# First graph layer of a fused GNN kernel: features times weights first, adjacency second

**Trace summary.** One profiled execution on the slowest core, in us unless ns is written; L12 is line 12 of the kernel. 1 busy time (PEld: TensorE's weight loads), 2 busy tenths in 40 slices (PEclk: granted clock), 3 DMA queues, 4 the chain that ended last, 5 costly groups with the idle time before them and its releaser, 6 DMA issues.

```text
span 1805.1 us, 38954 instructions
## 1 busy us (share of the span) xinstructions
PE 1737.3 (96%) x13632; PEld 1637.6 (91%) x13632; DVE 1679.3 (93%) x3602; ACT 1421.7 (79%) x3849; POOL 1317.4 (73%) x1813
## 2 busy tenths in 40 slices
PE   6899999999999999999999999999999999999994
PEld 6799999999999999999999999999999999999983
DVE  3689999999999999999999999999999999999985
ACT  3688888888888888888888888888888888888872
POOL 3577787777777777777787777777778777777763
PEclk8899999999999999999999999999999999999996
DMA  5000000000000000000000000000000000000000
GB/s 166 7 13 25 13 25 25 13 25 25 13 25 25 13 24 25 13 25 25 14 24 25 19 19 25 25 13 25 25 13 24 25 13 25 25 13 13 13 13 18
DMA packets 40834, 41.96 MB, mean 23 GB/s; under 512 B 2752, under 2 KB 40384, under 8 KB 40640
## 3 DMA queue, kind: packets, MB, share of 16 engines
q1 hardware_dynamic: 40640, 39.47, 7.3%
HBM read 22.69 MB, written 16.78 MB: 22 GB/s over the span
## 4 chain that ended last, share of the span: by engine, by line
PE 90%; DVE 6%; ACT 2%; issue 1%; POOL 1%; DMA 0%; DVEq 0%; SPq 0%; POOLq 0%
PE bank L260 26%; PE bank L262 25%; PE bank L261 25%; DVE x L887 4%; PE bank L398 3%; PE bank L378 2%; PE bank L455 2%; PE bank L452 2%; PE bank L500 2%; PE bank L464 2%; PE bank L425 1%; PE bank L387 1%; PE bank L299 0%; PE bank L323 0%; PE bank L363 0%
## 5 line engine op out<-in xcount | busy, mean ns | idle before, releaser
L1114 POOL TENSOR_TENSOR h_lo<-hv,h_hi 128x512 fp32r<-128x512 f32 x256 | 339.6, 1327 | 231.1 <-ACT h_hi L610 231.0
L260 PE MATMUL bank<-y_hi,w_hi 128*128 128x256 f32 x1024 | 299.9, 293 | 0.0
L260 PE MATMUL bank<-wo_hi,h_hi 128*128 128x258 f32 x1024 | 295.9, 289 | 0.5 <-POOL h_lo L1114 0.5
L262 PE MATMUL bank<-wo_hi,h_lo 128*128 128x258 f32 x1024 | 290.1, 283 | 0.0
L261 PE MATMUL bank<-wo_lo,h_hi 128*128 128x258 f32 x1024 | 287.9, 281 | 0.0
L261 PE MATMUL bank<-y_lo,w_hi 128*128 128x256 f32 x1024 | 287.2, 281 | 0.0
L262 PE MATMUL bank<-y_hi,w_lo 128*128 128x256 f32 x1024 | 286.6, 280 | 0.0
L604 ACT ACTIVATE elu<-bank 128x512 f32<-128x512 f32 x256 | 152.1, 594 | 70.5 <-PE bank L262 67.7
L260 PEld LDWEIGHTS bank<-y_hi,w_hi 128*128 128x128 f32 x1024 | 193.4, 189 | 7.6 <-issue 0.3
L706 ACT ACTIVATE att<-att,nm 128x128 f32<-128x128 f32 x512 | 198.5, 396 | 0.3 <-DVE nm L964 0.3
L261 PEld LDWEIGHTS bank<-wo_lo,h_hi 128*128 128x128 f32 x1024 | 194.8, 190 | 2.5
(11 more groups left out here) (165 smaller groups left out, 6267.0 us busy)
## 6 DMA issues: line engine op xcount, KB each, us to landing
x_in<-in_x SPq DMA_DIRECT2D x64, 256.0 KB, 3.0
out_x<-out_sb SPq DMA_DIRECT2D x64, 256.0 KB, 3.3
x1b<-in_w_heads_t SPq DMA_DIRECT2D x1, 1024.0 KB, 7.9
heads_in<-in_w_heads SPq DMA_DIRECT2D x1, 1024.0 KB, 8.5
hv<-in_w_t SPq DMA_DIRECT2D x1, 512.0 KB, 6.2
hv<-in_w_out_t SPq DMA_DIRECT2D x1, 512.0 KB, 5.0
out_sb<-in_w_out_t SPq DMA_DIRECT2D x1, 512.0 KB, 5.9
elu<-in_w SPq DMA_DIRECT2D x2, 256.0 KB, 8.0
```

Source lines behind the costliest of these rows:

```text
L260: nc.tensor.matmul(ps, a_hi, b_hi, start=start, stop=False)
L262: return nc.tensor.matmul(ps, a_lo, b_hi, start=False, stop=stop)
L1114: nc.gpsimd.tensor_tensor(h_lo[:, hc].rearrange("p c b n -> p c (b n)"), hv[:, h % 2], plain(h_hi[:, hc]).rearrange("p c b n -> p c (b n)" ...
```

**Old kernel.**

| what | us |
|---|---|
| median of three executions | 1809.95 (1806.81 to 1810.08) |
| profiled execution | 1806.87, its span 1805.1 |
| one step in the steady part (904.62 to 931.48 in the chain) | 26.87 |
| TensorE matmul busy, 800 to 1100 us | 297.65 of 300, clock 1.00 |
| VectorE busy, same stretch | 291.50 |
| ScalarE busy, same stretch | 246.50 |
| GpSimd busy, same stretch | 229.40 |
| DMA share, same stretch | 0.07 |

**Reference program.**

```python
Wi, Wj = W[:, :256], W[:, 256:]            # W is 256 x 512
mi = einsum('bkd,od->bko', x, Wi)
mj = einsum('bkd,od->bko', x, Wj)
deg = a.sum(axis=1)
out = deg[None, :, None] * (mi + b) + einsum('ij,bjo->bio', a, mj)
x = layernorm(x + out)                     # first layer
x = layernorm(x + second_layer(x, adj))    # four attention heads, an output head, a two-product FFN
```

**Change tried.** x is also given transposed (`x_t`), and its high and low parts are now those of the transposed x. The m products multiply each graph's transposed x with both weight halves side by side, 512 columns. The half for the neighbours (mj) is split into high and low parts, 256 columns; the other half (mi) is multiplied by the degree and added to x on VectorE. The b products multiply the adjacency with the mj of both graphs at once, 512 columns. The m products stand where the ax products stood in each engine's order, and all b products stand where those of graph 0 stood.

```diff
-            def ax_products(p, b):
+            def m_products(p, b):
...
                 for c in range(C):
-                    last = triple(bank[AX_BANK[b]][:, c * 2 * N:(c + 1) * 2 * N],
-                                  x_hi[:, i, b, c * P:(c + 1) * P], x_lo[:, i, b, c * P:(c + 1) * P],
-                                  ad_hi[:, :], ad_lo[:, :], c == 0, c == C - 1)
-                last.then_inc(S["ax"], 1)
+                    k = slice(W0 + 2 * c, W0 + 2 * c + 2)
+                    last = triple(bank[M_BANK[b]][:, :], xt_hi[:, i, b, c], xt_lo[:, i, b, c],
+                                  w_hi[:, k].rearrange("p s o -> p (s o)"), w_lo[:, k].rearrange("p s o -> p (s o)"),
+                                  c == 0, c == C - 1)
+                last.then_inc(S["m"], 1)
...
-            def b_products(p, b):
+            def b_products(p):
...
-                for k in range(2 * C):
-                    side, c = k // C, k % C
-                    cols = slice(N, 2 * N) if side == 0 else slice(0, N)
-                    last = triple(bank[B_BANK][:, b * F:(b + 1) * F], ax_hi[:, b, c, cols], ax_lo[:, b, c, cols],
-                                  w_hi[:, W0 + k], w_lo[:, W0 + k], k == 0, k == 2 * C - 1)
-                last.then_inc(S["b"], 1)
+                after(pe, S["mj_hi"], p, 2)
+                after(pe, S["mj_lo"], p, 2)
+                triple(bank[B_BANK][:, :], at_hi[:, :], at_lo[:, :], mj_hi[:, :, :].rearrange("p b o -> p (b o)"),
+                       mj_lo[:, :, :].rearrange("p b o -> p (b o)"), True, True).then_inc(S["b"], 1)
...
                 h_products(t.back(3), 1)
                 s2_transposes(t.back(4))
                 d1_products(t.back(5))
-                b_products(t.back(1), 0)
+                b_products(t.back(1))
 
                 after(pe, S["h_v"], t.back(3), 4, 1)
                 z2_products(t.back(4))
-                b_products(t.back(1), 1)
 
                 after(pe, S["lm1"], t.back(2), 2, 1)
                 h_products(t.back(3), 2)
...
                 after(pe, S["h_v"], t.back(3), 4, 3)
-                ax_products(t, 0)
+                m_products(t, 0)
                 pt_transposes(t.back(2), 0)
                 c_transposes(t.back(1))
                 pt2_transposes(t.back(4))
 
                 after(pe, S["yv"], t.back(5))
                 pt_transposes(t.back(2), 1)
-                ax_products(t, 1)
+                m_products(t, 1)
...
-            def ax_low(p, b):
-                if p.there():
-                    after(dve, S["ax_hi"], p, 2, b + 1)
-                    nc.vector.tensor_tensor(ax_lo[:, b].rearrange("p c n -> p (c n)"), bank[AX_BANK[b]][:, :],
-                                            plain(ax_hi[:, b].rearrange("p c n -> p (c n)")),
-                                            ALU.subtract).then_inc(S["ax_lo"], 1)
+            def mj_low(p, b):
+                if p.there():
+                    after(dve, S["mj_hi"], p, 2, b + 1)
+                    nc.vector.tensor_tensor(mj_lo[:, b], bank[M_BANK[b]][:, F:2 * F], plain(mj_hi[:, b]),
+                                            ALU.subtract).then_inc(S["mj_lo"], 1)
+                    if b == 0:
+                        after(dve, S["x_db"], p)
+                    part = x_in[:, p.slot(4), b]
+                    nc.vector.scalar_tensor_tensor(out=part, in0=bank[M_BANK[b]][:, 0:F], scalar=deg[:, 0:1], in1=part,
+                                                   op0=ALU.mult, op1=ALU.add).then_inc(S["mi"], 1)
...
             def x_bias(p):
                 if p.there():
                     k = p.slot(4)
-                    after(pool, S["x_lo"], p)
+                    x_arrived(pool, p)
...
-                x_bias(t.back(1))
+                x_bias(t)
```

More of the change, by code:

```diff
@@ L50, in over_steps, with graph_layers @@
         step(Pair(t, pairs))
-def graph_layers(nc, x, adj, adj_t, w0_t, b0, w_heads, w_heads_t, a_heads, w_out, w_out_t, a_out, w1, b1, w2, b2,
+def graph_layers(nc, x, x_t, adj, adj_t, w0_t, b0, w_heads, w_heads_t, a_heads, w_out, w_out_t, a_out, w1, b1, w2, b2,
                  gamma, beta, out):
@@ L74, in graph_layers @@
         wo_lo = sb("wo_lo", [P, HC, F + 2], F32R)
-        ad_hi = sb("ad_hi", [P, 2 * N], F32R)
-        ad_lo = sb("ad_lo", [P, 2 * N], F32R)
+        at_hi = sb("at_hi", [P, N], F32R)
+        at_lo = sb("at_lo", [P, N], F32R)
         mask = sb("mask", [P, N], BF16)
@@ L93, in graph_layers @@
         x_in = sb("x_in", [P, 4, 2, F])
[L94 to L97, removed]
+        xt_in = sb("xt_in", [P, 4, 2, C, N])
+        xt_hi = sb("xt_hi", [P, 2, 2, C, N], F32R)
+        xt_lo = sb("xt_lo", [P, 2, 2, C, N], F32R)
+        mj_hi = sb("mj_hi", [P, 2, F], F32R)
+        mj_lo = sb("mj_lo", [P, 2, F], F32R)
         v0 = sb("v0", [P, 2, F])
@@ L155, in graph_layers @@
         adj_f = out_sb[:, 1, 0, 0:N]
-        ad_f = out_sb[:, 1, 1, :]
+        at_f = out_sb[:, 1, 1, 0:N]
         w0_in = hv[:, :, :, :].rearrange("p i c n -> p (i c) n")
@@ L166, in graph_layers @@
         S2_BANK = 4
-        AX_BANK = (7, 1)
+        M_BANK = (7, 1)
         Z2_BANK = 6
@@ L182, in graph_layers @@
         D2_BANK = 4
-        FREE_BANK = min(set(range(8)) - {*AX_BANK, B_BANK, C_BANK})
+        FREE_BANK = min(set(range(8)) - {*M_BANK, B_BANK, C_BANK})
         sems = """
             adj_in c_in w0_in w12_in heads_in heads_t_in wo_in wo_t_in w_hi w_lo wa_p wao_p wa wao
-            mask mask_ones ident0 ident ad0 ad1 ad2 ad3 ad_done db
-            x_hi x_lo x_db ax ax_hi ax_lo b v0 bn0 mv0 ve0 rs0 x1 x1_hi x1_lo x1b c x1t f f_sb
+            mask mask_ones ident0 ident ad0 ad1 at_hi at_done db
+            xt_hi xt_lo x_db m mj_hi mj_lo mi b v0 bn0 mv0 ve0 rs0 x1 x1_hi x1_lo x1b c x1t f f_sb
             s1a s1b s1c s1d s1 s1t t1 z l1 lm1 nm1 e1 rc1 pn pt pt_hi pt_lo
@@ L196, in graph_layers @@
         x_in_s = [ctx.enter_context(nc.semaphore(f"x_in{i}_s")) for i in range(4)]
+        xt_in_s = [ctx.enter_context(nc.semaphore(f"xt_in{i}_s")) for i in range(4)]
         out_s = [ctx.enter_context(nc.semaphore(f"out{i}_s")) for i in range(4)]
@@ L207, in x_arrived, with xt_arrived @@
                 eng.wait_ge(x_in_s[p.slot(4)], (p.off // 4 + 1) * 16)
+        def xt_arrived(eng, p):
+            if p.there():
+                eng.wait_ge(xt_in_s[p.slot(4)], (p.off // 4 + 1) * 16)
         @block.sync
@@ L218, in load @@
                 if p.there():
+                    sp.dma_start(xt_in[:, p.slot(4)], x_t[p.off]).then_inc(xt_in_s[p.slot(4)], 16)
                     sp.dma_start(x_in[:, p.slot(4)], x_pairs[p.off]).then_inc(x_in_s[p.slot(4)], 16)
@@ L232, in _ @@
             sp.wait_ge(S["w_lo"], 1)
-            sp.wait_ge(S["ad_done"], 2)
+            sp.wait_ge(S["at_done"], 1)
             for c in range(C):
@@ L267, in ax_products @@
                 if b == 0:
-                    after(pe, S["x_hi"], p)
-                    after(pe, S["x_lo"], p)
+                    after(pe, S["xt_hi"], p)
+                    after(pe, S["xt_lo"], p)
                     if p.off == 0:
-                        pe.wait_ge(S["ad_done"], 2)
+                        pe.wait_ge(S["w_hi"], 1)
+                        pe.wait_ge(S["w_lo"], 1)
                 i = p.slot(2)
                 for c in range(C):
-                    last = triple(bank[AX_BANK[b]][:, c * 2 * N:(c + 1) * 2 * N],
-                                  x_hi[:, i, b, c * P:(c + 1) * P], x_lo[:, i, b, c * P:(c + 1) * P],
-                                  ad_hi[:, :], ad_lo[:, :], c == 0, c == C - 1)
-                last.then_inc(S["ax"], 1)
+                    k = slice(W0 + 2 * c, W0 + 2 * c + 2)
[3 more added lines that the diff above has]
+                last.then_inc(S["m"], 1)
             def y_products(m, u):
@@ L302, in s2_transposes @@
                 last.then_inc(S["s2t"], 1)
-            def b_products(p, b):
+            def b_products(p):
                 if not p.there():
                     return
[L307 to L311, removed]
-                for k in range(2 * C):
-                    side, c = k // C, k % C
-                    cols = slice(N, 2 * N) if side == 0 else slice(0, N)
-                    last = triple(bank[B_BANK][:, b * F:(b + 1) * F], ax_hi[:, b, c, cols], ax_lo[:, b, c, cols],
-                                  w_hi[:, W0 + k], w_lo[:, W0 + k], k == 0, k == 2 * C - 1)
-                last.then_inc(S["b"], 1)
+                if p.off == 0:
+                    pe.wait_ge(S["at_done"], 1)
+                after(pe, S["mj_hi"], p, 2)
+                after(pe, S["mj_lo"], p, 2)
+                triple(bank[B_BANK][:, :], at_hi[:, :], at_lo[:, :], mj_hi[:, :, :].rearrange("p b o -> p (b o)"),
+                       mj_lo[:, :, :].rearrange("p b o -> p (b o)"), True, True).then_inc(S["b"], 1)
             def z2_products(q):
@@ L515, in step @@
                 g_products(t.back(4), 1)
-                after(pe, S["ax_lo"], t.back(1), 2, 1)
```

(39 more changed lines are left out.)

**Forecast.** A ring of TensorE, ScalarE and VectorE was taken to set the pace: +1.4 us of m products less 0.45 idle and 0.15 earlier start, 0.8 us over about 61 repeats, 49 us, giving 1859 us, 8 in 10 between 1832 and 1873.

**Outcome.** The kernel now needs 3.5% more time.

The changed kernel takes 1872.88 us (median of four executions, 1870.17 to 1876.83) against 1810.01 us for the kernel before: a ratio of 1.035, with a 95% interval of 1.032 to 1.038. It is slower by 63 us, although TensorE has less to do. The profiled execution took 1875.22 us and its span was 1873.4 us.

A forecast was written before the change was run, and what follows sets the result against it.

The forecast's parts named there:

- a ring through TensorE, ScalarE and VectorE: Steady part: head 1's products, exponential, VectorE's 5.0 us up to v0, then head 3's products on bank 2; repeats every 26.87 us.
- The shorter b products bring nothing: TensorE between head 1 and head 3: b products shrink by 2.1 us, but TensorE will wait there for v0.
- The longer m products count in full: TensorE after v0: m products grow by 0.7 us per graph, both inside the ring, +1.4 us.
- 0.45 us idle ahead of the x1 transposes: TensorE's one idle between head 3 and the next head 1, set against the m products' growth: 0.45 us.
- 0.15 us of earlier start: Head 3's products on TensorE can start about 0.15 us earlier, set against the m products' growth.
- VectorE's two half-width operations stay off the ring: VectorE: two half-width operations for one full-width add about 0.1 us a graph, outside the critical stretch.
- The rival: VectorE's own work sets the pace once TensorE stops filling the stretch to v0: 26.6 us, about 1795 us; faster 0.12.
- an early finish of TensorE: Within the case for VectorE's own work: with TensorE's early finish used, the period is 26.6 us; no separate size given.
- The sum: Whole kernel: the repeating part grows by 0.8 us, over about 61 repeats 49 us, giving 1859 us.

**Why the prediction had the step right and the total too low.**

The main cause of the slowdown: the change takes TensorE work away where TensorE then only waits longer for VectorE, and adds TensorE work in the part of each step that starts after that wait. The wait is the one of head 3's products for v0, the sum of the first layer, which VectorE reads out of PSUM bank 2 before head 3 may write there. The steady step grew from 26.87 to 27.67 us; over 59 steps that is 47 us of the 68 by which the profiled executions differ (the medians differ by 63). What shows it is the m products of one graph moved from behind the wait to ahead of it, with nothing else changed in the work: the step fell to 26.64 us and the kernel to 1794.97 us, 78 us below the changed kernel and 15 below the kernel before. Of these 78 us, 59 steps of 1.03 us are 61 and the nine low-clock stretches, which went too, are 14.

Point by point:

- **What sets the pace.** The prediction said: not a full engine but a ring through TensorE, ScalarE and VectorE, closed by bank 2, which head 3 may write only once v0 has been read out of it. This holds for the changed kernel, where TensorE waits 1.73 us for v0 in each step. It is not quite so in the kernel before: there head 3 started 0.31 us after v0 had ended, straight behind head 2's products and with no wait, and what TensorE waited for was x1, the normalized first layer (0.45 us), which VectorE makes in the same unbroken row of work behind v0. Bank 2 became the closing wait only with the change. VectorE's stretch from head 1's ELU to v0 took 5.0 us in the kernels compared for it, whatever TensorE did meanwhile.
- **The shorter b products bring nothing.** Right, save for 0.14 us a step: with three quarters of the b products taken out of the kernel before, the step went from 26.87 to 26.73 us, and with 1.4 us of repeated b products added to the changed kernel it went from 27.67 to 27.70.
- **The longer m products count in full.** Right: 1.4 us more of them behind the wait, less the 0.45 us idle ahead of the x1 transposes that they filled and 0.15 us of earlier start, gave a forecast of 0.8 us. Measured 0.80, and by its parts 0.78: 1.38 us of m products, less 0.44 at the x1 transposes, less 0.26 by which head 3 starts earlier behind v0, plus 0.10 because the first product after the wait takes 0.22 us to the next instead of 0.12.
- **VectorE's two half-width operations stay off the ring.** Right, though they were sized too small: 0.1 us a graph was forecast, and the two (398 and 475 ns on average) in place of the one (665 ns) are 0.21 us. With one of the two cut to two columns the undisturbed step stayed at 27.67 us.
- **The rival, VectorE's own work at 26.6 us a step and 1795 us in all.** It did not come about here. Its sum was loose: 0.25 us off and 0.2 on lead from 26.87 to 26.82, and the other 0.2 was put to an early finish of TensorE that no row shows. A step of 26.64 us and a time of 1794.97 did come once the m products of one graph were moved; there TensorE still waited 0.35 us for v0 and VectorE only 0.18 us a step for ScalarE. That the numbers agree is in part chance, as the rival said nothing of moving work.
- **The sum.** This is the step that failed. The prediction took the growth of the step, 0.8 us, over about 61 repeats, 49 us, and let it stand for the whole difference; it put the clock, the start and the end at nothing without a reason. That term was sized well (59 steps, 47 us), but it is not all of it. In the profiled execution nine stretches in which TensorE's clock was granted at half, at 1.54 us each (13.9 us), and 7 us at the start and the end come on top. So 1859 us was forecast and 1872.88 measured, at the very edge of the range, whose top was 1873. The low-clock stretches could have been given a chance: the prediction itself put a new idle time of TensorE into every step. With that idle time filled by repeated b products all nine went and the kernel took 1858.51 us.

The Trainium skill says in "TensorE: Matmul & The Clock Gate", section "HAM oscillation — how this bites in real kernels", that a wait in a repeated loop can send TensorE back to its low clock, so that the work behind the wait starts slow, and that the extra time is half of the throttled time. The trace agrees in kind: the clock fell behind the 1.73 us wait, though in nine of 59 steps only; in the page's example every pass of the loop is hit, and the wait there is 3 to 5 us long. On the cost it nearly agrees: 16 products came 0.21 instead of 0.12 us apart, which is about 1.5 us more and a little under half of the 3.4 us that they took.

The Trainium skill says in "Perfetto Trace Analysis", section "Identifying the Most-Contended Engine", that the engine with the highest occupancy is the one to optimize first, and that TensorE is to be judged by its weight loads and not by its matmul busy time. In the changed kernel that names VectorE, with 288.27 of 300 us against 258.02 of weight loads. The trace does not bear out that less work on it is worth time by itself: with two of its operations in a step cut from 0.47 to 0.21 us the undisturbed step stayed at 27.67 us, while moving one graph's m products on TensorE took 1.03 us off it.

What stays open is why the low clock comes in some steps and not in others. The kernel before with a quarter of its b products has a wait of 1.72 us at the same place in each step, and none of its steps from the fifth on was long. The share of the slower start that belongs to the second input stream, to the weights that the first m products now need, and to the low clock was not separated either. And no run shortened VectorE's 5.0 us stretch itself; that it sets the length of the wait is read from the traces and from the two runs in which work ahead of the wait was added and taken away.

**What to carry to other kernels.**

In a pipeline whose engines run in fixed order, find the ring: which wait closes it, and which work stands between the end of that wait and what it waits for next. A ring has more than one wait that can close it, and a change can pass the part from one to another (here from x1 to v0). Work saved outside the ring is worth little (here 0.14 us of 2.1 us), and work added inside it counts in full less what idle time it fills, so a change that saves work overall can lose; where the order leaves it free, move the grown part to ahead of the wait. Then count what a new idle time of TensorE may do to its clock as a term of its own.

**What was not expected of the hardware.**

- The granted clock of TensorE fell to half for about 3.4 us in nine of 59 like steps, 0.8 to 1.5 us after the end of a wait of 1.73 us that the others had too; each time the step took 1.54 us more. With 0.35 us of wait left no step was long.
- A wait of the same length (1.72 us) in a step of 26.73 us brought no long step at all.
- VectorE's product of v with gamma (line 997, in the kernel before line 993) took 1002 ns instead of 769 on average though its operands are the same; the change also moved GpSimd's bias operation to another place in the step. The two do not run at the same time (the gamma operations at 920.19 to 922.12 us, the bias operation at 927.00 to 928.28), and with the m products of one graph moved on TensorE it took 711 ns with the bias operation in its new place. The cause stays open.
